# Maxima of six key chunks of the first attention unit, moved into the projection stage

## The chip, the cores and the metric

One core of a Trainium2 chip. The metric is the device time of one execution in microseconds (us), the median of several runs. Engines: PE (TensorE, products), DVE (VectorE), ACT (ScalarE), POOL (GpSimd), SP (SyncE, which here only issues DMAs). Line numbers are those of the kernel before.

## What is computed

One transformer layer on 4096 tokens of width 256, 16 heads of 16, causal with an ALiBi bias, then a mixture of 64 experts (8 chosen per token) with a shared expert. The change lies in the attention half:

```python
x = x + attn(layernorm(x), W_qkv, W_out)
# attn: q, k, v = split(x @ W_qkv);  s = q @ k.T / 4 - slope * |distance|, -inf above the diagonal
#       softmax(s) @ v, then @ W_out
x = x + moe(layernorm(x), ...)
```

## The kernel before

The tokens are cut into NB = 8 blocks of QB = 512. Four stages follow one another, each a block of five engine programs with a barrier behind it: `project`, `attend_and_route`, `experts`, `add_up`.

**`project`** runs over the eight blocks (`blocks`, the middle ones in a register loop). DVE takes the statistics of the next block (L569 to L574), ACT the root (`root_of`, L538), DVE normalises (L580); PE turns the block (L484), ACT copies it (`copy_turned`, L543). PE makes q and k in MC = 4 pieces of 128 rows (m = 0 to 3, two products each, L513), each into a PSUM bank of its own (`banks`), and v (L521). ACT copies a piece out (`whole`, L556), after the next block's root in its order. DVE cuts off its high bits (`parts`, L592), POOL subtracts for the low part (L477), SP stores both parts to HBM (L441). DVE copies v (L597), SP stores it (L444). The semaphore of each is waited on in program order: an engine stops at the first wait that isn't met.

**`attend_and_route`** works in units: a block of queries and a group of four heads (32 units). Unit 0 has all eight chunks of 512 keys. A softmax needs the maximum of each query's scores first: a tile is the scores of 128 queries of one head against one chunk, a product on PE (`tile_scores`, L895) and a maximum on DVE. A chunk has TB x HJ = 16 tiles; chunk 0 holds the diagonal, whose tiles are narrower and go through `diagonal_max` (L1251), which adds a mask.

For unit 0 this is a stage of its own, the lead: 64 pairs of tiles, alternating between two pairs of banks; PE waits until the pair before the last is taken. Then `split_top(0)` (DVE), `top_rows(0)` (PE), `copy_top(0)` (ACT) and `keep_top(0)` (SP, L832) write the maxima as further rows of the queries, on which unit 0's first scores wait. From then on PE and DVE make the maxima of the next unit between the score steps of this one, by tables computed ahead (`unit_tiles`, `tile_parts`); AHEAD = 4 steps' worth of unit 1's tiles come before the first score.

SP's order at the start of that stage: masks, eye, diagonal; the queries of unit 0 (`load_queries`, eight DMAs); eight chunks of keys (`load_keys`, eight DMAs a chunk: for each of two halves three of q or k parts and one of position rows); the unit rows (L841), seven constants (L842 to L848); queries of unit 1, three more chunks, six loads of values (`load_vals`, L825), queries of units 2 and 3; then `keep_top(0)`.

Of the kernel before, what the change touches and what calls it, by code (L numbers as in the profile page):

```python
# [29 lines left out]
F32 = mybir.dt.float32  # L30
# [262 lines left out]
K_KEPT = 11  # L293


def build(nc, x, w_qkv, w_out, gate_w, e_bias, w_packed, s_gate, s_up, s_down,
# [15 lines left out]
    with ExitStack() as kernel_scope:  # L312
# [17 lines left out]
        weights = sb(kernel_scope, "weights", [P, W_KEPT, W_ROW])  # L330
        w_in = [sem(kernel_scope, f"w_in{n}") for n in range(W_KEPT)]
        with ExitStack() as layer_scope:
            g_t = sb(layer_scope, "g_t", [P, DC, E])
            sg_t = sb(layer_scope, "sg_t", [P, DC, FS])
            su_t = sb(layer_scope, "su_t", [P, DC, FS])
            sd_t = sb(layer_scope, "sd_t", [P, FS // P, D])
            with ExitStack() as scope:
                project(nc, scope, sb, sem, x, w_qkv, gate_w, s_gate, s_up, s_down, c_ident, c_q_rows, c_k_rows,
                        q_rows_d, k_rows_d, qk_d, v_d, pair, single, mix, misc, ident, g_t, sg_t, su_t, sd_t)
            with ExitStack() as scope:  # L340
                attend_and_route(nc, scope, sb, sem, x, w_out, e_bias, q_rows_d, k_rows_d, c_masks, c_diagonal, c_eye, c_before,
                                 c_tri, c_slot, c_ids, c_spare, qk_d, v_d, slots_d, acc_d,
                                 pair, ring, mix, ident, g_t, sg_t, su_t, sd_t, keys, probs, queries, weights, w_in, w_packed)
# [19 lines left out]
def project(nc, scope, sb, sem, x, w_qkv, gate_w, s_gate, s_up, s_down, c_ident, c_q_rows, c_k_rows,  # L363
                        q_rows_d, k_rows_d, qk_d, v_d, pair, single, mix, misc, ident, g_t, sg_t, su_t, sd_t):
# [18 lines left out]
    banks = [single[0], single[1], mix, misc]  # L383
# [19 lines left out]
    rows_copied = sem(scope, "rows_copied")  # L403
    qk_stored = [sem(scope, f"qk_stored{m}") for m in range(MC)]
# [5 lines left out]
    def blocks(eng, body):  # L410

        body(0, 0, 0)
        body(1, 1, 0)
        with eng.Fori(1, NB // 2 - 1) as r:
            for half in range(2):
                body(2 * r + half, half, r)
        body(NB - 2, 0, NB // 2 - 1)
        body(NB - 1, 1, NB // 2 - 1)
# [5 lines left out]
    with nc.Block() as block:  # L424
        @block.sync
        def _(sp):
# [23 lines left out]

            sp.dma_start(q_rows_d, c_q_rows).then_inc(rows_copied, 16)
            sp.dma_start(k_rows_d, c_k_rows).then_inc(rows_copied, 16)
            for b in range(2):
                load(b + 2, b)
                body(b, b, 0)
            with sp.Fori(1, NB // 2 - 1) as r:
                for half in range(2):
                    load(2 * r + half + 2, half)
                    body(2 * r + half, half, r)
            for b in (NB - 2, NB - 1):  # L460
                body(b, b % 2, b // 2)
            for m in range(MC):
                sp.wait_ge(qk_stored[m], 16 * NB)
# [18 lines left out]
        def _(pe):  # L482
# [24 lines left out]

            def body(b, half, r):
                wait(pe, xt_copied, b + 1)
                for m in range(MC):  # L510
                    wait(pe, whole_done, MC * (b - 1) + m + 1)
                    for c in range(DC):
                        last = nc.tensor.matmul(banks[m][:], wq[:, c, m * P:(m + 1) * P], xn_t[:, half, c, :],  # L513
                                                start=(c == 0), stop=(c == DC - 1))
                    last.then_inc(qk_ready, 1)
                if follows(b):
                    turn_block(b + 1, 1 - half)
                wait(pe, v_copied, b)
# [4 lines left out]
                last.then_inc(v_ready, 1)  # L523
# [4 lines left out]
        def _(act):  # L528
# [19 lines left out]
            def body(b, half, r):  # L548
                if follows(b):
                    root_of(b + 1)  # L550
                for m in range(MC):
# [4 lines left out]
                    nc.scalar.activation(whole[:, m], banks[m][:], ACT.Copy, scale=scale).then_inc(whole_done, 1)  # L556
# [6 lines left out]
        def _(dve):  # L563
            dve.wait_ge(vpad_set, 4)

            def normalize(b, half, r):
                wait(dve, x_in[half], 16 * r + 16)
                for n in range(TB):
                    nc.vector.bn_stats(stats[:, n, :], xin[:, half, n, :]).then_inc(stats_done, 1)  # L569
# [4 lines left out]
                nc.vector.tensor_scalar_add(var_eps[:], meanvar[:, :, 1], EPS).then_inc(var_eps_done, 1)  # L574
                wait(dve, std_done, b + 1)
                nc.vector.reciprocal(rstd[:], std[:]).then_inc(rstd_done, 1)
                wait(dve, rstd_done, b + 1)
                wait(dve, xt_ready, b - 1)
                for n in range(TB):
                    nc.vector.tensor_scalar(xn[:, half, n, :], xin[:, half, n, :], meanvar[:, n, 0:1], rstd[:, n:n + 1],  # L580
                                            ALU.subtract, ALU.mult).then_inc(xn_done, 1)

            normalize(0, 0, 0)

            def body(b, half, r):
                if follows(b):
                    normalize(b + 1, 1 - half, r + half)
                for m in range(MC):
# [4 lines left out]
                                            ALU.bitwise_and).then_inc(high_done, 1)  # L593
                wait(dve, v_ready, b + 1)
# [3 lines left out]
                                      pair[1][:].rearrange("p a (n h w) -> p (a n) h w", h=H, w=HD)).then_inc(v_copied, 1)  # L598

# [3 lines left out]
def attend_and_route(nc, scope, sb, sem, x, w_out, e_bias, q_rows_d, k_rows_d, c_masks, c_diagonal, c_eye, c_before, c_tri,  # L603
                     c_slot, c_ids, c_spare, qk_d, v_d, slots_d, acc_d, pair, ring, mix, ident, g_t, sg_t, su_t, sd_t,
                     keys, probs, queries, weights, w_in, w_packed):
    masks = sb(scope, "masks", [P, 2, P], BF16)
    diagonal = sb(scope, "diagonal", [P, QB])
    eye = sb(scope, "eye", [P, HALF], BF16)
    vals = sb(scope, "vals", [P, V_KEPT, TB, HJ * VW])
    maxima = sb(scope, "maxima", [P, TB, HJ, NB])  # L610
# [71 lines left out]
    k_in = [sem(scope, f"k_in{n}") for n in range(K_KEPT)]  # L682
    v_in = [sem(scope, f"v_in{n}") for n in range(V_KEPT)]
    q_in = [sem(scope, f"q_in{n}") for n in range(QUERIES_KEPT)]
    rows_in = sem(scope, "rows_in")
    masks_in = sem(scope, "masks_in")
    diagonal_in = sem(scope, "diagonal_in")
# [96 lines left out]
    with nc.Block() as block:  # L784
        @block.sync
        def _(sp):
            sp.dma_start(masks[:], c_masks.bitcast(BF16)).then_inc(masks_in, 16)
            sp.dma_start(eye[:], c_eye.bitcast(BF16)).then_inc(masks_in, 16)
            sp.dma_start(diagonal[:], c_diagonal).then_inc(diagonal_in, 16)
# [46 lines left out]
            load_queries(0)  # L836
            for c in range(n_chunks(0)):
                load_keys(*chunks[c])
# [36 lines left out]
        def _(pe):  # L875
# [22 lines left out]
            def score_tile(v, t):  # L898
# [5 lines left out]
                if tile_place(v, t) >= RING:  # L904
                    pe.wait_ge(tiles_maxed, n_tiles(0) + tile_place(v, t) - RING + 1)
# [139 lines left out]
            for t in range(0, n_tiles(0), 2):  # L1045
# [3 lines left out]
                if t >= 4:  # L1049
                    pe.wait_ge(tiles_maxed, t - 2)  # L1050
# [196 lines left out]
        def _(dve):  # L1247
# [15 lines left out]
            def split_top(u):  # L1263

                dve.wait_ge(tiles_maxed, tiles_before[u + 1])
# [218 lines left out]
            dve.wait_ge(diagonal_in, 16)  # L1484
            for t in range(0, n_tiles(0), 2):
                r, n, j, hidden = tile_of(t)
                dve.wait_ge(lead_scored, t + 2)
                if r == 0:
                    for a in range(2):
                        diagonal_max(n, j + a, pair[t // 2 % 2][:, a, 0:QB - hidden]).then_inc(tiles_maxed, 1)  # L1490
                    continue
# [230 lines left out]
```

## Time and profile before

| | |
|---|---|
| median of 3 runs | 2353.66 us (2341.85 to 2357.69) |
| the profiled execution | 2346.77 us, span 2345.0 us |
| `project` | to about 121 us of the span |
| lead and top rows | to about 208 us |
| attention and routing | to about 2030 us |
| experts, adding up | to the end |
| PE / DVE / ACT / POOL busy, whole span | 88 / 72 / 56 / 26% |

Busy shares over the whole span mix the stages, so they are read by stretch. A timeline row gives the start, the length, the engine, the line, the operation with its tiles, and how many instructions it merges; in brackets how long the engine stood idle before it, and what released it. The length of a merged row runs from the first start to the last end. PE rows of fp32 products count two instructions for each product in the code.

### The profile page before, as it was taken

To read this page: it belongs to the slowest core of one execution; us is meant where nothing else is said; L and a number is where in the kernel's file an instruction comes from. 1 tells how busy PE (TensorE), PEld (TensorE's weight loads), DVE (VectorE), ACT (ScalarE), POOL (GpSimd) and SP (SyncE) were. 2 spreads that over 40 slices of the span, in tenths; PEclk is the share of its full clock that TensorE was granted. 3 is DMA by queue.
4 is the path that set the end of the run, shared out by engine and by line. 5 is a ranking of instruction groups with operands and counts; after the bars stand their busy time and mean duration, and the time that the engine had idled before them with its cause. 6 is when DMAs were issued, how large, how long until landed. Compare 5 with 4: busy or idle time off the path is not lost. (4 is left out here: it accounts for less than half of the span.)

```text
span 2345.0 us, 43472 instructions
## 1 busy us (share of the span) xinstructions
PE 2066.5 (88%) x16414; PEld 1027.0 (44%) x16414; DVE 1693.4 (72%) x3908; ACT 1314.0 (56%) x1640; POOL 600.8 (26%) x587
## 2 busy tenths in 40 slices
PE   6958999999999999999999999999999984387780
PEld 4513344334444444444444444444445553365660
DVE  3578999998999878978888888878877754122221
ACT  2202777877777777766767676666665641122230
POOL 2400111112000023000330023005023346566773
PEclk9955999999999999989999999999999987699995
DMA  6853344445222234222322233223232106299987
GB/s 211 319 120 94 124 143 136 133 145 164 71 60 68 71 98 120 67 55 70 100 74 65 56 98 79 55 76 89 62 93 49 49 19 234 73 221 217 178 152 244
DMA packets 212911, 266.89 MB, mean 114 GB/s; under 512 B 38147, under 2 KB 135085, under 8 KB 212689
## 3 DMA queue, kind: packets, MB, share of 16 engines
q1 hardware_dynamic: 171584, 200.36, 29.8%
q0 software_dynamic: 39440, 59.06, 10.8%
q10 hardware_dynamic: 1680, 4.72, 0.5%
q8 instruction: 130, 2.13, 0.4%
q14 instruction: 77, 0.62, 0.1%
HBM read 177.19 MB, written 119.72 MB: 127 GB/s over the span
## 5 line engine op out<-in xcount | busy, mean ns | idle before, releaser
L1099 ACT ACTIVATE probs<-pair 128x1024 f32<-128x1024 f32 (+3 forms) x1152 | 1094.8, 955 | 309.7 <-PE pair L918 227.2
L1260 DVE TENSOR_REDUCE maxima<-ring 128x1 f32<-128x512 f32 x1680 | 1061.8, 683 | 144.1 <-PE ring L895 140.7
L934 PE MATMUL mix<-probs,vals 128*32 128x256 f32 (+3 forms) x8192 | 675.0, 401 | 0.6 <-ACT probs L1099 0.4
L895 PE MATMUL ring<-keys,queries 50*128 50x512 f32 (+3 forms) x2176 | 646.5, 481 | 29.2 <-DVE maxima L1260 15.0
L918 PE MATMUL pair<-queries,keys 58*128 58x512 f32 (+3 forms) x2304 | 558.9, 409 | 7.5 <-ACT gate_up L1140 4.0
L895 PEld LDWEIGHTS ring<-keys,queries 50*128 50x128 f32 x2176 | 264.7, 186 | 514.6 <-DVE maxima L1260 310.8
L1251 DVE CUSTOM_DVE_ANT_0 ring<-ring,diagonal 128x512 f32<-128x512 f32 x496 | 234.4, 513 | 97.8 <-PE ring L895 96.5
L934 PEld LDWEIGHTS mix<-probs,vals 128*32 128x32 f32 x8192 | 163.0, 108 | 309.5 <-issue 207.4
L1210 POOL DMA_INDIRECT slots<-rows,index x256 | 250.9, 980 | 163.1 <-DVE index L1463 88.1
L918 PEld LDWEIGHTS pair<-queries,keys 58*128 58x128 f32 x2304 | 259.4, 188 | 58.8 <-issue 34.0
L1658 POOL DMA_INDIRECT acc<-ye,slot_n x128 | 197.2, 1541 | 90.8 <-ACT ye L1616 65.1
L1224 POOL TENSOR_TENSOR total_in<-total,chosen 128x64 f32<-128x64 f32 x8 | 3.0, 374 | 835.5 <-DVE chosen L1426 835.5
L1631 DVE COPY slot_t<-pair 128x512 f32<-128x512 f32 x64 | 44.2, 691 | 126.5 <-PE pair L1566 126.5
L1578 PE MATMUL pair<-slot_t,weights 128*128 128x256 f32 x512 | 124.9, 388 | 0.0
L1566 PE MATMUL pair<-ident,slot_n 128*128 128x128 f32 x256 | 42.3, 290 | 91.1 <-DMA slot_n<-slots 90.9
L1185 POOL DMA_DIRECT2D slots<-empty x64 | 34.6, 541 | 326.9 <-PE pair L918 244.9
L1616 ACT ACTIVATE ye<-ring,slot_n 128x256 f32<-128x256 f32 x128 | 53.7, 471 | 91.4 <-DMA acc<-ye,slot_n 83.4
L1638 DVE TENSOR_TENSOR xhid<-pair,xsilu 128x256 f32<-128x256 f32 x64 | 27.2, 424 | 101.0 <-ACT xsilu L1608 99.1
L1578 PEld LDWEIGHTS pair<-slot_t,weights 128*128 128x128 f32 x512 | 94.7, 195 | 11.1 <-issue 0.4
L1107 ACT COPY top_out<-pair 8x512 f32<-8x512 f32 x32 | 18.4, 576 | 125.6 <-PE pair L970 125.6
L895 PE MATMUL pair<-keys,queries 50*128 50x512 f32 (+3 forms) x128 | 49.0, 767 | 38.9 <-DVE maxima L1492 18.7
L1608 ACT ACTIVATE xsilu<-pair 128x256 f32<-128x256 f32 x64 | 24.6, 384 | 99.7 <-PE pair L1578 99.7
(154 smaller groups left out, 1573.2 us busy)
## 6 DMA issues: line engine op xcount, KB each, us to landing
keys<-qk_parts SPq DMA_DIRECT2D x864, 64.0 KB
vals<-v_padded SPq DMA_DIRECT2D x144, 256.0 KB, 2.9
weights<-in_experts SPq DMA_DIRECT2D x64, 384.0 KB, 6.7
slots<-empty POOLq DMA_DIRECT2D x64, 324.0 KB, 2.8
slot_n<-slots SPq DMA_DIRECT2D x64, 324.0 KB, 3.6
qk_parts<-parts SPq DMA_DIRECT2D x32, 512.0 KB, 2.8
queries<-qk_parts SPq DMA_DIRECT2D x192, 64.0 KB
v_padded<-vpad SPq DMA_DIRECT2D x8, 1024.0 KB, 5.0
```

What stands on the lines that cost most here:

```text
L895: return nc.tensor.matmul(into[:, 0:QB - hidden], queries[rows, u % QUERIES_KEPT, l, n * P:(n + 1) * P], keys[rows, (chunks_before[u] + r) ...
L918: last = nc.tensor.matmul(into[:, a, 0:n], keys[rows, at, l, k % TB * P:(k % TB + 1) * P], queries[rows, u % QUERIES_KEPT, l, 0:n], start= ...
L934: last = nc.tensor.matmul(mix[VW * j:VW * (j + 1), first:end], vals[:, at, k % TB, VW * j:VW * (j + 1)], probs[:, i % PROBS, j, first:end] ...
L1099: nc.scalar.activation(probs[:, i % PROBS, 2 * l:2 * l + 2, 0:n], pair_of(("scores", u, i, l))[:, :, 0:n], ACT.Exp).then_inc(pair_taken, 1)
L1210: nc.gpsimd.indirect_dma_start(slots_d, bass.IndirectOffsetOnAxis(ap=index8[:, n, k:k + 1], axis=0), rows[:, b % 2, n, :], None, bounds_ch ...
L1251: return nc.vector.tensor_tensor_reduce(scores, scores, diagonal[:, 0:width], 1.0, LOWEST, ALU.add, ALU.max, maxima[:, n, j:j + 1, 0])
L1260: nc.vector.tensor_reduce(maxima[:, n, j:j + 1, r], tile_bank(v, t)[:, 0:QB - hidden], AX.X, ALU.max).then_inc(tiles_maxed, 1)
L1566: last = nc.tensor.transpose(pair[e % 2][:, 0, c * CAP + s * P:c * CAP + (s + 1) * P], slot_n[:, e % LOADS, s, c * P:(c + 1) * P], ident[:])
L1578: last = nc.tensor.matmul(pair[e % 2][:, 1, k * CAP:(k + 1) * CAP], weights[:, e % W_KEPT, first:first + FE], slot_t[:, e % 2, c, :], star ...
L1616: nc.scalar.activation(ye[:, e % 4, s, :], ring[:, e % 2, s * D:(s + 1) * D], ACT.Copy, scale=slot_n[:, e % LOADS, s, W_COL + e:W_COL + e ...
L1631: nc.vector.tensor_copy(slot_t[:, e % 2].rearrange("p c s -> p (c s)"), pair[e % 2][:, 0, :]).then_inc(slot_copied, 1)
L1658: nc.gpsimd.indirect_dma_start(acc_d[a], bass.IndirectOffsetOnAxis(ap=slot_n[:, e % LOADS, s, ID_COL:ID_COL + 1].bitcast(I32), axis=0), ye ...
```

## The change

`project` makes the maxima of LEAD_CHUNKS = 6 of unit 0's eight chunks, in blocks 2 to 7: block b works on chunk b - 2, sixteen tiles. Chunks 6 and 7 stay in the lead. For that:

- SP, behind block b's stores, loads chunk b - 1 (`load_lead`); with chunk 0 the queries of unit 0; behind the last block the chunks 6 and 7. The loads of unit 0's queries and keys leave the start of the next stage, and the diagonal mask moves ahead.
- The tiles use two banks, `mix` and `misc`; the four pieces of q and k share the other two, so piece m waits for the copy of piece m - 2 of the same block.
- PE issues a tile after each of the eight products of q and k, two after the turn, one after each piece of v, and two at the end. A tile waits for the maximum of the tile before the last.
- DVE takes a maximum after each statistic, after the variance, after the reciprocal, after each two normalisations, after each high part, two ahead of the copy of v and two behind it.
- The register loops of `project` are written out.

```diff
+LEAD_CHUNKS = NB - 2
+LEAD_TILES = LEAD_CHUNKS * TB * HJ
 ...
-    banks = [single[0], single[1], mix, misc]
+    banks = [single[0], single[1]]
+    lead_banks = [mix, misc]
 ...
+    def lead_tile(b, t):
+        return b - 2, t // HJ, t % HJ, t // HJ * P if b == 2 else 0
 ...
+            def load_lead(c):
+                if c == 0:
+                    sp.wait_ge(rows_copied, 32)
+                for m in range(MC):
+                    sp.wait_ge(qk_stored[m], 16 * (c + 1))
+                for a in range(2):
 ...
+                    for n, part in enumerate(K_PART):
+                        sp.dma_start(k_to[a * HALF + n * HD:a * HALF + (n + 1) * HD, c],
+                                     k_rows[part, 0, a, :, :, bass.ts(c, QB)]).then_inc(k_in[c], 16)
+                    sp.dma_start(k_to[a * HALF + QK_ROWS:a * HALF + TOP_ROW, c],
+                                 k_places[a, :, :, bass.ts(c, QB)]).then_inc(k_in[c], 16)
 ...
+            for b in range(NB):
+                if b + 2 < NB:
+                    load(b + 2, b % 2)
                 body(b, b % 2, b // 2)
+                if b:
+                    load_lead(b - 1)
+            load_lead(NB - 1)
 ...
+            def score_lead(b, t):
+                if b < 2:
+                    return
+                r, n, j, hidden = lead_tile(b, t)
+                if t == 0:
+                    pe.wait_ge(k_in[r], 16 * 2 * (len(K_PART) + 1))
 ...
+                count = TB * HJ * r + t
+                if count >= 2:
+                    pe.wait_ge(lead_maxed, count - 1)
+                rows = slice(j % 2 * HALF, j % 2 * HALF + TOP_ROW)
+                nc.tensor.matmul(lead_bank(b, t)[:, 0:QB - hidden], queries[rows, 0, j // 2, n * P:(n + 1) * P],
+                                 keys[rows, r, j // 2, hidden:QB], start=True, stop=True).then_inc(lead_scored, 1)
 ...
-                    wait(pe, whole_done, MC * (b - 1) + m + 1)
+                    wait(pe, whole_done, MC * b + m - 1)
                     for c in range(DC):
-                        last = nc.tensor.matmul(banks[m][:], wq[:, c, m * P:(m + 1) * P], xn_t[:, half, c, :],
+                        last = nc.tensor.matmul(banks[m % 2][:], wq[:, c, m * P:(m + 1) * P], xn_t[:, half, c, :],
                                                 start=(c == 0), stop=(c == DC - 1))
-                    last.then_inc(qk_ready, 1)
+                        if c == DC - 1:
+                            last.then_inc(qk_ready, 1)
+                        score_lead(b, DC * m + c)
 ...
-            load_queries(0)
-            for c in range(n_chunks(0)):
-                load_keys(*chunks[c])
 ...
-            for t in range(0, n_tiles(0), 2):
+            for t in range(LEAD_TILES, n_tiles(0), 2):
 ...
```

SP at the turn from one block to the next. Before (the program's second block, behind the first):

```order
L444 DMA v_padded<-vpad 128x4x512
L449 DMA xin<-in_L_attn_x 128x4x256
L441 DMA qk_parts<-parts 128x2x512 x4
L444 DMA v_padded<-vpad 128x4x512
```

After (block 2's stores, and what stands ahead of block 3's):

```order
L456 DMA qk_parts<-parts 128x2x512 x4
L459 DMA v_padded<-vpad 128x4x512
L485 DMA keys<-qk_parts 16x2x512 x3
L487 DMA keys<-k_rows 2x2x512
L485 DMA keys<-qk_parts 16x2x512 x3
L487 DMA keys<-k_rows 2x2x512
L464 DMA xin<-in_L_attn_x 128x4x256
```

The eight loads of a chunk (here chunk 1, for block 3) stand between a block's store of v and the next load of x.

DVE in one block. Before (the program's second block):

```order
L569 BN_STATS stats<-xin 128x6 x4
L572 BN_AGGR meanvar<-stats 128x2 x4
L574 TENSOR_SCALAR var_eps<-meanvar 128x4
L576 RECIPROCAL rstd<-std 128x4
L580 TENSOR_SCALAR xn<-xin,meanvar,rstd 128x256 x4
L592 TENSOR_SCALAR parts<-whole 128x512 x4
L597 COPY vpad<-pair 128x64x16
```

After (block 3, up to the reciprocal of the standard deviation):

```order
L644 BN_STATS stats<-xin 128x6
L639 TENSOR_REDUCE maxima<-mix 128x1
L644 BN_STATS stats<-xin 128x6
L639 TENSOR_REDUCE maxima<-ring 128x1
L644 BN_STATS stats<-xin 128x6
L639 TENSOR_REDUCE maxima<-mix 128x1
L644 BN_STATS stats<-xin 128x6
L639 TENSOR_REDUCE maxima<-ring 128x1
L649 BN_AGGR meanvar<-stats 128x2 x4
L651 TENSOR_SCALAR var_eps<-meanvar 128x4
L639 TENSOR_REDUCE maxima<-mix 128x1
L655 RECIPROCAL rstd<-std 128x4
```

The aggregation and the variance, which the root waits for, now stand behind four maxima.

SP at the start of `attend_and_route`. Before:

```order
L787 DMA masks<-c_masks 128x256
L788 DMA eye<-c_eye 128x64
L789 DMA diagonal<-c_diagonal 128x512
L804 DMA queries<-qk_parts 16x2x512 x3
L806 DMA queries<-q_rows 2x2x512
```

After:

```order
L886 DMA masks<-c_masks 128x256
L887 DMA eye<-c_eye 128x64
L936 DMA keys<-k_rows 8x11x512 x4
L937 DMA wo<-in_L_attn_W_out 128x2x256
```

The unit rows and constants, which stood behind 72 loads of queries and keys, now follow the first two loads; all that stands behind them up to `keep_top(0)` is as before.

## Rows read from the trace of the kernel before

**Rows 1.** Windows: stretch, length, busy by engine, PE clock, DMA share, GB/s

```profile
50.00:75.00 25.00, 25.00 (x87) 14.96 (x86) 17.02 (x50) 7.73 (x15) 10.85 (x8) 1.00 0.94 328
...
150.00:175.00 25.00, 17.57 (x46) 6.46 (x46) 25.00 (x23) 0.00 (x0) 0.00 (x0) 0.50 0.72 112
...
2080.00:2100.00 20.00, 13.48 (x68) 10.72 (x66) 4.89 (x9) 6.04 (x16) 14.71 (x10) 1.00 0.94 224
```

**Rows 2.** Timeline, PE in block 3 of project, to the next block's first products

```profile
59.63 3.60 PE L513 MATMUL ring<-xn_t,wq 128*128 128x512 f32 x8
...
66.49 1.04 PE L484 MATMUL pair<-ident,xn 128*128 128x128 f32 x8
...
67.37 3.62 PE L521 MATMUL pair<-wq,xn_t 128*128 128x256 f32 x16
...
70.82 3.60 PE L513 MATMUL ring<-xn_t,wq 128*128 128x512 f32 x8
```

**Rows 3.** Timeline, DVE, ACT and POOL in the same block

```profile
59.83 1.23 DVE L597 COPY vpad<-pair 128x1024 f32<-128x1024 f32 x1 [2.69 <-PE pair L521]
...
60.97 1.39 DVE L569 BATCH_NORM_STATS2 stats<-xin 128x6 f32<-128x256 f32 x4
...
63.08 1.08 ACT L556 ACTIVATE whole<-ring 128x512 f32<-128x512 f32 x2
...
63.38 1.38 DVE L580 TENSOR_SCALAR xn<-xin,meanvar,rstd 128x256 f32<-128x256 f32 x4
...
64.68 0.75 DVE L592 TENSOR_SCALAR parts<-whole 128x512 int32<-128x512 int32 x2
...
65.18 5.42 POOL L477 TENSOR_TENSOR parts<-whole,parts 128x512 f32<-128x512 f32 x4 [5.69 <-DVE parts L592]
...
65.61 1.23 DVE L592 TENSOR_SCALAR parts<-whole 128x512 int32<-128x512 int32 x1 [0.18 <-ACT whole L556]
```

**Rows 4.** Timeline, maxima on DVE (diagonal, pairs, single) and two tiles on PE

```profile
134.12 0.73 DVE L1251 CUSTOM_DVE_ANT_0 pair<-pair,diagonal 128x512 f32<-128x512 f32 x1
...
193.94 10.27 DVE L1492 TENSOR_REDUCE maxima<-pair 128x2 f32<-128x1024 f32 x9
...
213.69 4.87 DVE L1260 TENSOR_REDUCE maxima<-ring 128x1 f32<-128x512 f32 x8
...
240.39 0.50 PE L895 MATMUL ring<-keys,queries 50*128 50x512 f32 x2
```

**Rows 5.** Timeline, SP's issues (a store of v, first queries, chunk 0) and PE's first tiles

```profile
61.28 0.37 SPq L444 DMA_DIRECT2D v_padded<-vpad  x1
...
122.46 1.36 SPq L804 DMA_DIRECT2D queries<-qk_parts  x3
...
125.85 1.24 SPq L815 DMA_DIRECT2D keys<-qk_parts  x3
...
129.32 0.63 SPq L817 DMA_DIRECT2D keys<-k_rows  x1
...
131.53 1.22 PE L895 MATMUL pair<-keys,queries 50*128 50x512 f32 x4 [16.64 <-DMA keys<-k_rows]
```

**Rows 6.** Timeline, SP's unit rows, its last queries, the top rows; ACT's first exponentials

```profile
158.55 1.48 SPq L841 DMA_DIRECT2D keys<-k_rows  x4
...
192.84 0.28 SPq L806 DMA_DIRECT2D queries<-q_rows  x1
...
207.63 1.52 SPq L832 DMA_DIRECT2D queries<-top_out  x2
...
214.71 3.02 ACT L1099 ACTIVATE probs<-pair 128x1024 f32<-128x1024 f32 x3 [5.80 <-PE pair L924]
```

**Rows 7.** The clock: timeline of PE's first and last products; window 117 to 118

```profile
23.46 6.17 PE L513 MATMUL ring<-xn_t,wq 128*128 128x512 f32 x8 [1.10 <-ACT xn_t L543]
...
111.28 3.62 PE L521 MATMUL pair<-wq,xn_t 128*128 128x256 f32 x16
...
117.00:118.00 1.00, 0.00 (x0) 0.00 (x0) 0.00 (x0) 0.00 (x0) 0.00 (x0) 0.61 0.85 326
```

More of the change, by code:

```diff
@@ L363, in project @@
 def project(nc, scope, sb, sem, x, w_qkv, gate_w, s_gate, s_up, s_down, c_ident, c_q_rows, c_k_rows,
-                        q_rows_d, k_rows_d, qk_d, v_d, pair, single, mix, misc, ident, g_t, sg_t, su_t, sd_t):
+                        q_rows_d, k_rows_d, qk_d, v_d, pair, single, mix, misc, ident, g_t, sg_t, su_t, sd_t,
+            c_diagonal, keys, queries, diagonal, maxima, k_in, q_in, diagonal_in):
     MC = 2 * D // P
@@ L410, in blocks, with lead_bank @@
     def blocks(eng, body):
[L412 to L418, printed above, removed]
+        for b in range(NB):
+            body(b, b % 2, b // 2)
+    def lead_tile(b, t):
+        return b - 2, t // HJ, t % HJ, t // HJ * P if b == 2 else 0
+    def lead_bank(b, t):
+        return lead_banks[t % 2]
     def follows(b):
@@ L451, in _ @@
+            sp.dma_start(diagonal[:], c_diagonal).then_inc(diagonal_in, 16)
             sp.dma_start(q_rows_d, c_q_rows).then_inc(rows_copied, 16)
             sp.dma_start(k_rows_d, c_k_rows).then_inc(rows_copied, 16)
[L453 to L459, printed above, removed]
@@ L522, in body @@
                                                 wq[:, c, 2 * D:3 * D], start=(c == 0), stop=(c == DC - 1))
[L523 removed]
+                    if n == TB - 1:
+                        last.then_inc(v_ready, 1)
+                    score_lead(b, 10 + n)
+                for t in range(14, 16):
+                    score_lead(b, t)
             blocks(pe, body)
@@ L564, in _, with max_lead, take_stats, take_variance @@
             dve.wait_ge(vpad_set, 4)
[L566 to L569, printed above, removed]
+            def max_lead(b, t):
+                if b < 2:
+                    return
+                r, n, j, hidden = lead_tile(b, t)
+                if b == 2 and t == 0:
+                    dve.wait_ge(diagonal_in, 16)
+                dve.wait_ge(lead_scored, TB * HJ * r + t + 1)
+                scores = lead_bank(b, t)[:, 0:QB - hidden]
+                if b == 2:
+                    nc.vector.tensor_tensor_reduce(scores, scores, diagonal[:, 0:QB - hidden], 1.0, LOWEST, ALU.add,
+                                                   ALU.max, maxima[:, n, j:j + 1, 0]).then_inc(lead_maxed, 1)
+                else:
+                    nc.vector.tensor_reduce(maxima[:, n, j:j + 1, r], scores, AX.X, ALU.max).then_inc(lead_maxed, 1)
+            def take_stats(b, half, n):
+                if n == 0:
+                    wait(dve, x_in[half], 16 * (b // 2) + 16)
+                nc.vector.bn_stats(stats[:, n, :], xin[:, half, n, :]).then_inc(stats_done, 1)
+            def take_variance(b):
                 for n in range(TB):
```

101 lines of the change are left out of this document (68 added, 33 removed).

## The prediction

> **What bounds the kernel now.** I read the windows first, then the timeline of one block of `project`, then that of the stretch behind it. In `project` PE has no idle time: 25.00 of 25 us busy at clock 1.00, while VectorE (DVE) is busy 17.02 [rows 1]. A block takes 11.2 us, the distance of two first products [rows 2]. Its PE work is 16 instructions of 0.43 (eight products, each in two), eight transposes, and sixteen instructions of 3.62 together for v [rows 2]. Then comes the lead, the maxima of unit 0: DVE 25.00 of 25, PE 17.57 at clock 0.50 [rows 1]. It is bound by the maxima, 10.27 us for nine pairs, 1.14 a pair [rows 4], and ends at 204.2. Its 96 tiles of six chunks are what moves. The way back into attention is three steps: top rows, their copy, and `keep_top(0)`, which SP issues at 207.63; the first exponential starts at 214.71 [rows 6]. A fact easily missed: SP is busy issuing loads from 158.55 to 193.12 [rows 6], hidden behind the lead until now.
>
> **What leaves the lead.** Six of eight chunks: 48 of 64 pairs, about 48 x 1.14 = 55 us of DVE (less some for the narrow diagonal tiles), and the wait for queries and chunk 0 (122.46 to 131.53 [rows 5]).
>
> **What enters `project`, per block from block 2 on.** Sixteen tiles on PE (two in 0.50 at full clock [rows 4], so 0.22 apart) and sixteen maxima on DVE (eight in 4.87 [rows 4], 0.61 each). DVE busy would be 11.2 x 17.02/25 = 7.6 plus 9.8 = 17.4 us: already 6.2 above the present block, so DVE, not PE, is the floor. Four waits come on top. I follow a block from V, the end of the preceding block's copy of v.
>
> 1. *Keys.* SP issues chunk b-2 behind block b-1's store of v, and that store waits for the copy V. So: 0.1 for the semaphore (an estimate), 0.37 for the store [rows 5], eight loads in 4.10 (125.85 to 129.95) and landing 1.58 (to PE's start at 131.53) [rows 5]. First tile t0 at V + 6.2. It could have gone at V + 0.7, behind maximum 14 of the block before. Behind the waiting tile stands all of the block's PE work, and DVE stands at M0 (Mn is the maximum of tile n). The load of the v store (1 MB) may push the keys back by another 1 us.
> 2. *Clock.* PE has one product left at V and then idles about 6 us. After the last product (111.28 + 3.62 = 114.9) the granted clock was 0.61 in 117 to 118 [rows 7], so it fell from 2.4 to 1.2 GHz some 2.3 us into idleness: it will fall here in every block. At the first products it took 6.17 for eight against 3.60 later [rows 7, 2]: from half rate s = 5.1 us solves 6.17 = s + (8 - s/0.86) x 0.43 + 0.16, where 0.16 is what 3.60 has over 8 x 0.43. From t0 to t3 are three products (0.86) and three tiles (0.22), 3.24 at full and 6.5 at half rate, so 5.1 + 1.4/2 = 5.8. With the tile's own 0.4 and a semaphore (0.1, an estimate), and M3 (0.61): M3 ends at t0 + 6.9.
> 3. *The root in front of `whole`.* The product of m = 2 now takes the bank of m = 0, so waits for ScalarE's copy `whole`, and ScalarE has the next block's root ahead of it, whose variance stands behind M3. From the end of the statistics to the first copy is 62.36 to 63.08, and the copy 0.6 [rows 3]; then a product and t4: M4 starts 2.8 behind M3 where DVE alone would need 0.6. M5 follows a product and a tile later (1.1), M6 and M7 each 1.3 (0.61 and two normalisations of 0.345 [rows 3]): M7 starts 6.5 behind M3.
> 4. *The port between DVE and GpSimd.* The third high part takes 1.23, not 0.37, and ends 0.3 behind a GpSimd subtraction of 1.36 [rows 3]. The maxima between the high parts read PSUM and may pass; each further high part still waits: 0.1 + 1.36 + 0.3 = 1.75. From M7's start: 0.61 + 0.4 + 3 x 1.75 + three maxima 1.83 + copy 1.23 = 9.35. Without that wait it would be 2.1 less.
>
> Sum: 6.2 + 6.9 + 6.5 + 9.35 = 28.95, so 29 us for a block of 11.2.
>
> Row 1 bears on term 2: PE at 13.48 of 20 kept clock 1.00 in the experts, and at 17.57 of 25 stayed at 0.50 in the lead [rows 1]. The same 70% stays where it was. I take the first branch, since each block begins with close products that lift the clock; the sum is then +58 us. The Trainium skill, *TensorE: Matmul & The Clock Gate*, section "A second HAM failure mode: psum-queue depth-cycling", says that small idle times while PE cycles through PSUM banks make the clock swing, and cost throughput though the median product is fast. That speaks against this change; by it the sum would lie towards +110, the price of rival 2, and no row here shows two banks in turn at full clock.
>
> **The whole stretch.** Before, V of block 2 is 61.06 [rows 3], so V of block 1 is 49.9; the bank change delays block 1 by 0.7 (its m = 2 waited for nothing): 50.6. Block 2 needs queries too, sixteen issues in 7.5 [rows 5]: t0 at 50.6 + 0.5 + 7.5 + 1.6 = 60.2, and V = 60.2 + 6.9 + 6.5 + 9.35 - 1 (the widest diagonal maxima take 0.73 [rows 4], the narrow ones less than a plain one; an estimate) = 82. Four blocks of 28.95 give 197.8. Block 7 has no root or statistics: t7 at t0 + 5.8 + 4 x 1.08, M7 0.5 later, so 6.2 + 10.6 + 9.35 = 26.1 and V = 223.9. SP then stores v and issues two chunks (0.5 + 8.2), and with 0.5 for the change of stage attention starts at 233.1.
>
> Now the lead that is left costs 2.8 (until the masks have landed and a first pair is scored, an estimate from the issues and landing above) + 16 x 1.14 + 3.4 (204.2 to 207.63) = 24.5. But SP must first issue masks and eye (0.9, two issues of 0.4) and the chain that took 158.55 to 193.12, 34.6 [rows 6]: `keep_top(0)` goes at 233.1 + 35.5 = 268.6, so the 11 us by which the loads outlast the lead are a new wait. Unit 1's first sixteen tiles run meanwhile, so the first exponential follows at once: 1.5 issue, 1.6 landing, 0.8 scores (an estimate): 272.5 against 214.7. **Shift +58 us.** Attention then has the same order and tables; the deleted register loops of `project` cost nothing visible, as PE has no gap there, and I count them zero. The constants moved to the outer scope change no traffic.
>
> The profiled execution took 2346.8 (span 2345.0 and 1.8 around it): 2405. The median of the runs shown is 6.9 above it, so 2412 on that basis; I name 2408.
>
> **Rivals.**
> 1. *Forecast*, 62%: 2408, bounded by small terms: tiles' weight loads not hidden (0.3 a tile where PE paces, +9 in all), or landing 1 us later (+6).
> 2. *The clock stays at 1.2 GHz* through blocks 2 to 7, 12%: products 1.72, tiles 0.43, so t0 to M3's end 7.7, to M7 10.3, and 13.2 to V: 37.4 a block, 8.5 more, six blocks +52: 2460. For it: the 70% of the lead at 0.50. Against: the products are close together once freed, as at the start of `project`.
> 3. *Milder*, 13%: PE's clock does not fall (-2.6 a block) and the maxima between the high parts let GpSimd finish (-2.1): six blocks -28: 2380. For it: the trace has no high part separated by a PSUM read.
> 4. *Not slower*, 11%: the chunk is there when the block asks. If the keys land within 0.7 us of V instead of 6.2, the 5.5 us go and PE never idles long enough, another 2.6: 20.9 a block, -48: 2360. It decides at M14: a landing before that costs nothing. Against it the order: the loads stand behind a store that waits for V.
> 5. *Faster*, 2%: no wait but DVE's 17.4 a block, and SP's chain shortened: V of block 7 near 153, first exponential near 202 by SP's chain, -13, still under 1%.
>
> About 1% (23 us) is what a measurement of this kernel can tell from no change. Cases 1 and 2 are slower by more, 3 lies at the edge (4 of its 13 within), 4 is within, half of 5 faster: faster 0.01, same 0.17, slower 0.82. Range 2370 to 2450: it holds case 1, case 3 and halfway to case 2, and leaves out about 2 in 10.
>
> **What would show it.** Right: in `project` blocks of 27 to 31 us from block 3 on; PE's first tile of a block released by the DMA of keys; clock 0.50 at each block's start and 1.00 later; the copy `whole` of m = 0 behind the root; high parts over 1 us; `keep_top(0)` released by nothing, right behind the last queries load, some 10 us after ScalarE's copy of the top. Wrong: blocks near 21 us (case 4) with tiles waiting on maxima only, clock 1.00 throughout (3) or 0.50 throughout (2), or a `keep_top` that waits for the top, in which case SP's chain was not the bound and 10 us fall away. A change of the time in attention or the experts would contradict the claim that only the first 275 us change.

## The result, and the profile after

| | before | after |
|---|---|---|
| median | 2347.97 us (2341.85 to 2357.69) | 2448.60 us (2445.57 to 2454.54) |
| ratio | | 1.042, 95% interval 1.0375 to 1.0465 |
| profiled execution | 2346.77, span 2345.0 | 2450.68, span 2448.9 |
| `project`, mean distance of two copies of v (blocks 2 to 7) | 11.05 us | 36.2 us |
| masks issued (start of attention's stage) | 121.11 | 277.81 |
| first exponential | 214.71 | 318.44 |

Medians are of four executions each. Ratios leave out an execution that lies over 1.5% above the fastest of its kernel; that concerns two of the twelve of pairs_early_norm below, with which its ratio of means would be 0.998, and none of any other kernel.

The kernel became 4.2% slower: about 100 us where 58 were forecast. All of it lies ahead of the first exponential, which comes 103.7 us later: six blocks of `project` cost 150.6 more, the end of `project` 6 more (its last loads), and the lead with its way back 53 less.

The windows of after that answer to [rows 1] (stretch, length, busy by engine in the order PE, weight loads, DVE, ACT, POOL, then PE clock, DMA share, GB/s):

```profile
100.00:125.00 25.00, 16.82 (x50) 7.55 (x49) 15.64 (x31) 3.38 (x6) 5.07 (x4) 0.96 0.39 139
125.00:150.00 25.00, 20.80 (x27) 6.70 (x28) 8.61 (x22) 2.37 (x5) 0.00 (x0) 0.50 0.08 25
```

PE, which had 25.00 of 25 busy in `project`, now waits; and from 125 to 150 it is busy 20.80 us but at clock 0.50, with 27 instructions where before there were 87. DVE is idle most of that time.

PE in blocks 3 and 4 of after, timeline (start, length, engine, line, operation, count, then the idle time ahead and what ended it). L557 is a tile, L565 a product of q and k. It answers to [rows 2]:

```profile
94.61 0.79 PE L557 MATMUL mix<-keys,queries 50*128 50x512 f32 x1 [7.42 <-DMA keys<-k_rows]
...
103.57 1.13 PE L565 MATMUL ring<-xn_t,wq 128*128 128x512 f32 x2 [2.00 <-ACT whole L616]
104.62 0.50 PE L557 MATMUL mix<-keys,queries 50*128 50x512 f32 x1
...
106.11 0.49 PE L557 MATMUL ring<-keys,queries 50*128 50x512 f32 x1
...
127.08 0.79 PE L557 MATMUL mix<-keys,queries 50*128 50x512 f32 x1 [7.78 <-DMA keys<-k_rows]
...
129.81 0.79 PE L557 MATMUL ring<-keys,queries 50*128 50x512 f32 x1
...
138.17 2.07 PE L565 MATMUL ring<-xn_t,wq 128*128 128x512 f32 x2 [2.12 <-ACT whole L616]
```

Blocks 3 to 6 have two waits each, one of 7 us for the keys and one of 2 us for ScalarE's copy; block 7, which has no root to make, has only the first. A tile and the product behind it take 1.49 us at full clock (104.62 to 106.11) and 2.73 at half (127.08 to 129.81). The forecast had 1.08 and 2.15.

DVE in the same two blocks: the aggregation behind M3, M7, the third and fourth high part (L691), the copy of v. It answers to [rows 3]:

```profile
102.22 0.37 DVE L649 BATCH_NORM_AGGREGATE meanvar<-stats 128x2 f32<-128x6 f32 x4
...
109.60 0.69 DVE L639 TENSOR_REDUCE maxima<-ring 128x1 f32<-128x512 f32 x1
...
112.78 1.10 DVE L691 TENSOR_SCALAR parts<-whole 128x512 int32<-128x512 int32 x1
...
114.41 1.11 DVE L691 TENSOR_SCALAR parts<-whole 128x512 int32<-128x512 int32 x1
...
117.63 1.21 DVE L699 COPY vpad<-pair 128x1024 f32<-128x1024 f32 x1
...
136.70 0.49 DVE L649 BATCH_NORM_AGGREGATE meanvar<-stats 128x2 f32<-128x6 f32 x4
...
149.18 0.69 DVE L639 TENSOR_REDUCE maxima<-ring 128x1 f32<-128x512 f32 x1 [1.39 <-PE ring L557]
...
157.77 1.22 DVE L699 COPY vpad<-pair 128x1024 f32<-128x1024 f32 x1
```

The clock in windows of 3 us, two of block 3 and those of block 4, which answer to [rows 7]:

```profile
96.00:99.00 3.00, 3.00 (x4) 0.79 (x3) 1.30 (x4) 0.00 (x0) 0.00 (x0) 0.50 0.10 35
99.00:102.00 3.00, 2.57 (x6) 0.66 (x4) 1.61 (x4) 0.00 (x0) 0.00 (x0) 0.99 0.00 0
...
120.00:123.00 3.00, 0.00 (x0) 0.00 (x0) 0.37 (x2) 0.00 (x0) 0.00 (x0) 0.99 1.01 351
123.00:126.00 3.00, 0.00 (x0) 0.00 (x0) 0.00 (x0) 0.00 (x0) 0.00 (x0) 0.50 0.41 115
...
132.00:135.00 3.00, 3.00 (x4) 0.79 (x3) 1.03 (x2) 0.00 (x0) 0.00 (x0) 0.50 0.00 0
135.00:138.00 3.00, 1.05 (x2) 0.28 (x1) 1.27 (x6) 0.57 (x2) 0.00 (x0) 0.50 0.01 3
...
150.00:153.00 3.00, 3.00 (x14) 1.93 (x14) 2.02 (x5) 1.01 (x1) 1.98 (x2) 0.96 0.15 57
```

In block 3 it is back 4.5 us behind the first tile and stays. In block 4 it falls from 2.4 to 1.2 GHz in the wait for the keys, is still low at the root's gap, and comes back only at 150, some 23 us behind the block's first tile. The length of a block follows it: behind their first tiles blocks 3 to 6 spent 4.5, 23.2, 11.0 and 20.6 us at 1.2 GHz, and they took 32.0, 40.1, 34.8 and 38.2 us.

SP in after, at a turn between blocks and at the way back into attention, with ScalarE's copy of the top rows and the first exponential; it answers to [rows 5, 6]:

```profile
86.93 0.36 SPq L459 DMA_DIRECT2D v_padded<-vpad  x1
87.46 2.87 SPq L485 DMA_DIRECT2D keys<-qk_parts  x3
...
277.81 0.37 SPq L886 DMA_DIRECT2D masks<-c_masks  x1
...
313.83 0.28 SPq L904 DMA_DIRECT2D queries<-q_rows  x1
314.15 1.51 SPq L930 DMA_DIRECT2D queries<-top_out  x2
...
304.35 0.57 ACT L1202 COPY top_out<-pair 8x512 f32<-8x512 f32 x1 [49.40 <-PE pair L1065]
...
318.44 2.17 ACT L1194 ACTIVATE probs<-pair 128x1024 f32<-128x1024 f32 x2 [12.21 <-PE pair L1019]
```

`keep_top(0)` goes right behind the last queries load, 9.2 us after ScalarE has the top rows. The later `keep_top`s stand 104.7, 104.6 and 104.7 us behind those of before (400.73 against 296.04, 483.64 against 379.00, 566.64 against 461.97): the first stages set the whole difference.

### The profile page after: what moved, and what is told of

Same layout as the page of the kernel before. It is cut to its first block and busy times, and to the rows that moved or that the text cites. A ratio compares the mean times of both kernels' runs of the same rounds, so it can differ in the third digit from the quotient of the medians.

```text
span 2448.9 us, 43303 instructions
## 1 busy us (share of the span) xinstructions
PE 2130.5 (87%) x16414; PEld 1042.6 (43%) x16414; DVE 1702.3 (70%) x3948; ACT 1314.5 (54%) x1640; POOL 598.0 (24%) x587
## 3 DMA queue, kind: packets, MB, share of 16 engines
q8 instruction: 131, 2.15, 0.4%
## 5 line engine op out<-in xcount | busy, mean ns | idle before, releaser
L1280 POOL DMA_DIRECT2D slots<-empty x64 | 34.7, 542 | 310.8 <-PE pair L1013 243.6
L565 PE MATMUL ring<-xn_t,wq 128*128 128x512 f32 x128 | 95.7, 857 | 11.7 <-ACT whole L616 10.6
L513 POOL TENSOR_TENSOR parts<-whole,parts 128x512 f32<-128x512 f32 x32 | 40.7, 1276 | 218.6 <-DVE parts L691 218.6
```

The costliest lines, as they stand in the source:

```text
L565: last = nc.tensor.matmul(banks[m % 2][:], wq[:, c, m * P:(m + 1) * P], xn_t[:, half, c, :], start=(c == 0), stop=(c == DC - 1))
```

## The experiments

Ratios are to the kernel before, measured on the same chip. "Block" is the mean distance of two copies of v from block 1 to 7, "first exp." the start of the first exponential, both in the profiled execution (in the kernel before 11.05 and 214.71 us). queries_behind and tile_price have one execution each and no ratio.

| kernel | block, us | first exp., us | median, us | ratio (95%) |
|---|---|---|---|---|
| after | 36.2 | 318.44 | 2448.60 | 1.0420 (1.0375 to 1.0465) |
| warm_wait | 32.0 | 292.13 | 2435.01 | 1.0364 (1.0331 to 1.0397) |
| root_behind | 33.4 | 299.35 | 2433.38 | 1.0332 (1.0292 to 1.0372) |
| loads_ahead | 25.3 | 247.33 | 2382.95 | 1.0128 (1.0093 to 1.0163) |
| ahead_root_behind | 21.8 | 227.10 | 2360.72 | 1.0009 (0.9979 to 1.0038) |
| ahead_root_top | 23.1 | 228.82 | 2360.85 | 1.0007 (0.9983 to 1.0031) |
| pairs | 19.6 | 206.47 | 2343.24 | 0.9986 (0.9954 to 1.0017) |
| pairs_early_norm | 19.3 | 204.91 | 2346.98 | 0.9955 (0.9919 to 0.9990) |
| loads_only | 11.6 | 221.05 | 2361.21 | 1.0042 (1.0013 to 1.0070) |
| first_chunk_early | 11.05 | 208.05 | 2342.41 | 0.9964 (0.9935 to 0.9992) |

### The wait for the keys: loads_ahead and warm_wait

loads_ahead moves the loads of a chunk ahead of the block's stores:

```diff
+                if b:
+                    load_lead(b - 1)
                 body(b, b % 2, b // 2)
-                if b:
-                    load_lead(b - 1)
```

> The changed kernel with one move: SP issues the keys of a chunk ahead of the stores of the following block, so a block earlier than they are used. Theory (the keys' wait, and the clock that falls in it, make the blocks long): first tiles no longer wait on keys, no idle of 7 us, clock 1.00 through the blocks; a block is 0.7 to the first tile, 5.5 to the fourth maximum (tile step 1.48 as the changed kernel's trace shows at full clock), 7.4 to the eighth, 9.2 to the copy of v, 23 us against 36; keep_top(0) near 224 against 314, total 2350 to 2370. Rival (waiting tile by tile between two banks keeps PE at 1.20 GHz whatever the keys do): blocks near 32, total near 2410. Rival (the loads only move the wait to another place, DMA being the bound): blocks stay above 33, total above 2420.

Two thirds of the loss went (1.042 to 1.0128), but blocks 3 to 6 took 25.7 to 27.4 us, not the 23 expected, and the whole 2382.95, not 2350 to 2370. From block 3 on no first tile waited for keys. PE (timeline) shows what is left:

```profile
78.26 0.49 PE L557 MATMUL ring<-keys,queries 50*128 50x512 f32 x1
80.75 1.13 PE L565 MATMUL ring<-xn_t,wq 128*128 128x512 f32 x2 [2.00 <-ACT whole L616]
81.80 0.49 PE L557 MATMUL mix<-keys,queries 50*128 50x512 f32 x1
82.22 2.03 PE L565 MATMUL ring<-xn_t,wq 128*128 128x512 f32 x2
```

The 2-us gap at the root is followed by a fall of the clock: 1.13 for a product before and just behind it, 2.03 from 82.22 on. The same happens in blocks 3 to 6, behind the gap or still in it. Block 7 has no root and no such gap; its clock stays at 1.00 and it takes 20.7 us. So the wait costs more than its length: 27.3 us against 20.7 in blocks 4 to 6, for 2.0 to 2.1 us of waiting.

warm_wait keeps PE busy in the wait for the keys with eight (in block 2 thirteen) products whose result the first tile overwrites:

```diff
+                if t == 0:
+                    for n_warm in range(8 if b > 2 else 13):
+                        nc.tensor.matmul(lead_bank(b, t)[:], wq[:, 0, 0:P], xn_t[:, b % 2, 0, :], start=True, stop=True)
                     pe.wait_ge(k_in[r], 16 * 2 * (len(K_PART) + 1))
```

> The changed kernel, in which PE makes eight products of no use (thirteen in block 2) into the bank of the first tile while it waits for the keys; the keys come as late as before. Theory (the clock falls in the idle time and costs some 6 us a block): granted clock 1.00 at the first tiles, blocks near 30 in place of 36, total near 2415. Rival (the gaps between tiles hold the clock down): the clock falls behind the useless products too, total within 10 us of 2448.

The clock holds through that wait and falls at the next one (windows):

```profile
84.00:90.00 6.00, 6.00 (x15) 2.66 (x14) 0.00 (x0) 0.00 (x0) 0.00 (x0) 1.00 0.90 276
96.00:99.00 3.00, 1.10 (x3) 0.34 (x3) 1.09 (x6) 1.18 (x3) 0.00 (x0) 0.99 0.00 0
99.00:108.00 9.00, 9.00 (x12) 2.74 (x12) 3.48 (x9) 1.19 (x2) 0.00 (x0) 0.50 0.00 0
```

So in block 3 PE was at full clock until the root's gap, and at half rate for the 9 us of the window behind it. Blocks 3 and 5, where the clock was low that long, took 34.7 and 34.8 us; in block 6 it stayed at 1.00 through the same gap, and the block took 29.9, the 30 that were expected. The whole was 0.6% shorter where 33 us were expected; as the intervals of 1.0364 and 1.0420 overlap, the blocks show the gain and the medians do not.

### The root in front of the copies: root_behind and ahead_root_behind

Both put the next block's root behind the second copy; the second also has the loads ahead.

```diff
-                if follows(b):
-                    root_of(b + 1)
                 for m in range(MC):
 ...
                     nc.scalar.activation(whole[:, m], banks[m % 2][:], ACT.Copy, scale=scale).then_inc(whole_done, 1)
+                    if m == 1 and follows(b):
+                        root_of(b + 1)
```

> Only ScalarE's order changes: the next block's root stands behind the second copy of a block's first four, no longer ahead of the first. Theory A (the root in front of the copies makes PE stand for 2 us, and that second idle time lets the clock fall again, which costs more than the 2 us): the wait of PE's product for `whole` goes, the clock comes back about 5 us behind each first tile and stays, blocks of 30 us in place of 36.2: about 2415. Theory B (the wait for the keys alone puts the clock to half rate for the whole block, as the last block of the changed kernel, which has no root, took 35.0 us too): blocks of 34 to 35, about 2440.

33.4 us a block lies between the theories, nearer to B. The root's wait is gone, yet the clock, low from the wait for the keys, comes back late all the same. Windows of its block 4, whose first tile started at 126.27:

```profile
126.00:129.00 3.00, 2.73 (x4) 0.79 (x4) 1.03 (x2) 0.00 (x0) 0.00 (x0) 0.50 0.50 171
...
138.00:141.00 3.00, 3.00 (x6) 0.89 (x6) 1.74 (x5) 0.60 (x1) 0.00 (x0) 0.83 0.01 3
```

12 to 13 us at half rate here, with PE busy in every window; in block 6 the clock was back 5 us behind the first tile, and the block took 30.05 us, as theory A had it, against 34.3 in block 4. Either gap alone can lose the clock, and how long it stays lost differs from block to block.

> The loads of a chunk stand ahead of the block's stores (as in loads_ahead) and the root behind the second copy. Theory A (the wait for the keys and the root are together all that a block takes beyond its work): PE never idles for over 1 us, clock 1.00 from the second to the last block, blocks of 20.7 us (the one block without a root in loads_ahead), the last copy of v near 175 against 200.6 there: 2357. Theory C (the tiles' exposed weight loads or the clock pace the block even then): blocks of 24 to 27, 2370 to 2383.

Theory A holds from block 3 on: the blocks took 20.5, 20.9, 20.9, 20.8 and 20.7 us, and 2360.72 us is level with the kernel before. Block 2 still waited 2.24 us for its keys; the clock fell behind that wait, and the block took 26.9 us. The windows of blocks 4 to 6:

```profile
100.00:125.00 25.00, 24.24 (x66) 10.10 (x65) 20.67 (x42) 4.80 (x8) 5.08 (x4) 1.00 0.68 214
125.00:150.00 25.00, 24.22 (x65) 10.14 (x65) 20.54 (x47) 4.42 (x8) 5.09 (x4) 1.00 0.48 154
```

PE is busy 24 of 25 us at clock 1.00, DVE 21: the block is now paced by its work. The two waits, with the clock that they cost, are nearly the whole loss: of the 103.7 us at the first exponential 12.4 are left (227.10 against 214.71), and the ratio is not told apart from 1. Half of those 12.4 are block 2's 6 us. A sum from the rows says why there was no gain even so: a chunk moved saves 8 x 1.14 = 9.1 us of lead [rows 4] and costs 20.8 - 11.2 = 9.6 in `project`.

### The price of a tile: tile_price

The kernel before, its blocks written out, with six tile-shaped products (no maximum, their result is overwritten) in each of four blocks:

```diff
+                return {3: 1, 4: 1, 5: 6 * (m == MC - 2) * c, 6: 2 * c}.get(b, 0)
 ...
+                        for _ in range(tiles(b, m, c)):
+                            if b == 4:
+                                pe.wait_ge(xt_copied, b + 1)
+                            nc.tensor.matmul(banks[m + 1][:], queries[0:50, 0, 0, 0:P],
+                                             keys[0:50, 0, 0, :], start=True, stop=True)
```

> The kernel before with its blocks written out, and six small products (50 rows, as a tile, no maximum, output overwritten) added to blocks 3 to 6, where PE is the bound without idle time: block 3 one behind each of the first six products, block 4 the same with a met wait in front of each, block 5 all six in a row, block 6 two behind each second product. Prediction's price (0.22 a tile): each of the four blocks 11.2 + 1.3 = 12.5. Exposed weight loads at each change between a product and a tile (what the changed kernel's 1.48 for a product and a tile suggests, 0.62 a tile): block 3 14.9, block 4 the same, block 6 about 13.7, block 5 near 12.7.

The copies of v (timeline, DVE):

```profile
59.97 1.23 DVE L605 COPY vpad<-pair 128x1024 f32<-128x1024 f32 x1 [2.77 <-PE pair L526]
74.90 1.22 DVE L605 COPY vpad<-pair 128x1024 f32<-128x1024 f32 x1 [3.27 <-PE pair L526]
89.83 1.22 DVE L605 COPY vpad<-pair 128x1024 f32<-128x1024 f32 x1 [3.27 <-PE pair L526]
102.81 1.23 DVE L605 COPY vpad<-pair 128x1024 f32<-128x1024 f32 x1 [3.27 <-PE pair L526]
116.58 1.23 DVE L605 COPY vpad<-pair 128x1024 f32<-128x1024 f32 x1 [3.27 <-PE pair L526]
```

Against 11.2 without: 14.93 singly (0.62 a tile), 14.93 with a wait that is already met (it costs nothing), 12.98 in a row (0.30 each) and 13.77 in pairs (0.43 each). These are distances in one execution, at clock 1.00. The weight loads (timeline) suggest why:

```profile
75.65 0.18 PEld L519 LDWEIGHTS ring<-keys,queries 50*128 50x128 f32 x1 [0.76 <-issue]
76.08 0.30 PEld L512 LDWEIGHTS ring<-xn_t,wq 128*128 128x128 f32 x2 [0.24 <-issue]
...
93.07 0.19 PEld L512 LDWEIGHTS mix<-xn_t,wq 128*128 128x128 f32 x1 [0.24 <-issue]
...
94.87 1.22 PEld L519 LDWEIGHTS ring<-keys,queries 50*128 50x128 f32 x6 [0.76 <-issue]
```

Between products of one kind a load follows the last by 0.24 + 0.19, inside the product's 0.43. Ahead of a tile the load starts 0.76 behind the one before, when the product has ended: so it seems that at each change of kind one load of about 0.19 lies open, two for a single tile. 0.22 + 2 x 0.19 = 0.60 fits the 0.62, and 0.22 + 0.19 = 0.41 the 0.43 of a tile in a pair. A tile differs from the products in its rows (50 against 128) and in its number format (one instruction each, where a product has two); which of the two opens the load was not told apart.

### SP's chain: queries_behind and ahead_root_top

```diff
+            keep_top(0)
             load_queries(2)
             load_queries(3)
-            keep_top(0)
```

> The changed kernel, in which SP issues the queries of units 2 and 3 behind keep_top(0) in place of ahead of it. Theory (SP's loads end later than the lead, so they bound keep_top(0)): it goes at 307.4 in place of 314.2, 6.8 us earlier, as ScalarE's copy of the top ends at 304.9; total near 2442. Rival (the top bounds it): no change.

From the masks to `keep_top(0)` it took 27.5 us (282.61 to 310.11) in place of 36.3, so the loads were the bound. The whole of its one execution, 2468.91 us, says nothing on the whole time: its masks went 4.8 us later, and the lead it had at unit 1 was lost again in the later units, at a mean clock of 0.914 over the whole span against 0.923.

> As ahead_root_behind, and SP issues keep_top(0) ahead of the queries of units 2 and 3. If SP's chain of loads is what the first scores wait for: some 6 to 8 us less than ahead_root_behind, so about 2350, within 1% of the kernel before. If the top rows themselves are the bound by then: no change against ahead_root_behind.

The step from the last copy of v to `keep_top(0)` shrank from 43.0 us (179.78 to 222.81) to 35.6 (187.41 to 222.97), but the two ratios are equal. 7 us are no more than these intervals tell apart, and its profiled execution lost as much elsewhere: the clock fell in three blocks of `project`, which took 24 us in place of 20.8, and in attention from 330 to 350. What the move is worth on the whole time is open.

### Loads without maxima: loads_only and first_chunk_early

loads_only is the kernel before with all the loads of unit 0 in `project`; first_chunk_early loads only the queries (ahead of block 3's stores) and chunk 0 (behind block 6's); `load_lead` here takes 0 for the queries and 1 for the chunk.

```diff
+                if b == 3:
+                    load_lead(0)
                 body(b, b % 2, b // 2)
+                if b == 6:
+                    load_lead(1)
```

> The kernel before, with one part of the change alone: the keys and the queries of unit 0 are loaded in project (each chunk a block behind its stores), all maxima stay in the lead. Theory (the maxima and their waits are what costs; the loads alone save the wait of the lead's start): the lead starts near 124 in place of 131.5, project hardly longer, SP's chain of 35 us hidden behind the lead of 71 us: total 5 to 8 us under before. Rival (the DMA queues of project are full, 0.94 busy in the trace of before, and 0.5 MB more a block lengthens it): project 4 to 8 us longer, total as before or above.

Slower by 0.4%, as the rival had it. Per block SP now issues eight loads on top of five stores and the load of x; blocks take 11.6 us, and DVE's statistics wait for x (2.64 us at 75.56; in that block before has no such wait). The DMA share is 1.00 and 1.02 from 50 to 100, where it was 0.94 and 0.91, so SP's order and full DMA queues are not told apart. The last two chunks stand in front of the stage's end, so the masks go at 135.37 against 121.11.

> The kernel before, in which `project` only loads the queries of unit 0 (ahead of block 3's stores) and chunk 0 of the keys (behind block 6's stores), and the next stage loads chunks 1 to 7. No maxima move. If the wait for queries and chunk 0 at the start of the lead (122.46 to 131.53) is all that it takes away: the lead starts 6 to 8 us earlier, and the whole is 6 to 8 us (0.3%) shorter than before. Rival: SP's issues push the stores of blocks 3 and 6 back and PE waits there: no difference.

0.36% faster, as expected. The first pair of the lead starts at 124.30, not 131.53 [rows 5], and `keep_top(0)` goes at 200.97, not 207.63 [rows 6].

### Tiles in pairs: pairs and pairs_early_norm

pairs is ahead_root_top with two tiles behind each second product and each second piece of v. pairs_early_norm also puts DVE's statistics, variance and normalisations ahead of the maxima of tiles 2 to 5.

```diff
-                        score_lead(b, DC * m + c)
+                    for c in range(DC):
+                        score_lead(b, DC * m + c)
 ...
-                    score_lead(b, 10 + n)
+                    if n % 2:
+                        score_lead(b, 9 + n)
+                        score_lead(b, 10 + n)
```

> ahead_root_top with the tiles two by two behind each second product (and behind each second piece of v) in place of one behind each product. By tile_price a tile costs PE 0.43 us in pairs against 0.62 singly, 14 such tiles a block: up to 2.7 us of PE less, until VectorE's 17.5 us of work a block are the bound. Theory (PE's change between products and tiles paces the block of 20.8): blocks of 18.5 to 19.5, 8 to 13 us less than ahead_root_top: about 2350. Rival (VectorE and GpSimd's port pace it already): blocks stay at 20.5 or more, 2360.

> As pairs, and VectorE takes the four statistics with two maxima between them, then the variance, two maxima, the reciprocal, and the normalisations two and two ahead of the maxima of tiles 4 and 5. In pairs the turn of the next block waited 1.42 us for the normalisations. Theory: that wait goes, blocks of 20.5 us become 19 to 19.5, the whole 5 to 8 us shorter than pairs: about 2337, 0.5% below the kernel before. Rival (VectorE's maxima pace the block and PE then waits for them instead): blocks stay at 20 or more, 2343.

pairs: 18.3 to 20.5 us a block. In blocks 2 to 6 the turn waits 1.3 to 1.4 us for a normalisation. In blocks 2 and 3 the clock stays, and they take 18.4 and 19.0; in blocks 4 to 6 it falls behind that wait, the first products of v run slow, and they take 20.5 (timeline, PE):

```profile
137.61 1.09 PE L520 MATMUL pair<-ident,xn 128*128 128x128 f32 x8 [1.42 <-DVE xn L664]
...
139.06 3.56 PE L578 MATMUL pair<-wq,xn_t 128*128 128x256 f32 x8
...
143.04 2.00 PE L578 MATMUL pair<-wq,xn_t 128*128 128x256 f32 x8
```

With the early normalisation the turn no longer waits; blocks of 18.1 and 18.4 stand beside some of 20 in which the clock still fell, though PE had no idle time over 0.9 us there. This is the one form of the change whose ratio ends below 1 (0.9955, the interval just short of it), a gain too small to be firm. It is not told apart from pairs, nor from first_chunk_early, which moves no maximum: first exponentials at 204.91, 206.47 and 208.05 leave 1.6 and 3.1 us to the maxima moved.

## Why the prediction held in sign and missed in size

The mechanism was right in kind: two waits, one for keys that stand behind the store of v, one for the root, in blocks 3 to 6, a clock lost in waiting, and SP's chain as a new wait. What was mis-sized is the block: 29 us forecast, 36.2 measured. That 2448.60 still lies inside the range of 2370 to 2450, by 1.4 us, is luck: the range had taken in half the way to rival 2, and the forecast's own steps do not lead there. By these steps (V is the end of the preceding copy of v):

| step | forecast | block 3 | block 4 |
|---|---|---|---|
| 1, V to the first tile | 6.2 | 7.8 | 8.2 |
| 2, to the end of M3 | 6.9 | 7.6 | 9.6 |
| 3, to the start of M7 | 6.5 | 7.4 | 12.5 |
| 4, to the end of the copy of v | 9.35 | 9.2 | 9.8 |
| sum | 28.95 | 32.0 | 40.1 |

1. *Keys.* Right in kind (each first tile is released by the DMA of keys), 1.6 to 2.0 short: the eight issues took 5.5 and 6.2 us, not 4.10. In block 3 the first three, right behind the store of v, took 2.87, where [rows 5] has 1.24. The prediction had named 1 us for this and left it out of the sum.
2. *Clock.* The step that failed. It took 5.1 us at half rate from the start of the program [rows 7] as the price in each block. That was the lower end: 4.5 us in block 3, 23.2 in block 4, 11.0 and 20.6 in blocks 5 and 6. And it charged the fall only once, though step 3 has a second gap: in block 5 the clock had come back before that gap and fell again behind it.
3. *Root.* The wait of 2.0 to 2.1 us is there, but it was counted as a delay of its own length. loads_ahead and warm_wait show that it takes the clock too, in most blocks.

   In both steps the tile was priced at 0.22; singly it costs 0.62, and 1.0 at half rate (2.73 - 1.72). The bound named for it was 0.3 more a tile; it is 0.4, and more at half rate.
4. *Port.* Right: 9.2 and 9.8, with high parts of 1.10 and 1.11, which end 0.28 us behind a subtraction of GpSimd (113.88 behind 113.60, 115.52 behind 115.24).

The lead's end and SP's chain were right: masks to `keep_top(0)` 36.3 us against 35.5 forecast, stage start 44.7 us later than forecast, first exponential 45.9. Nearly all of the miss is in the blocks: the last copy of v ends at 267.0, 43.1 later than forecast. Attention did not change.

Of the rivals, the second (clock at half rate throughout, 37.4 us a block, 2460) came nearer than the forecast (2408), though its mechanism holds only in part, since each block ends at full clock. The Trainium skill, *TensorE: Matmul & The Clock Gate*, section "A second HAM failure mode: psum-queue depth-cycling", on which the sum would have gone towards +110, describes throughput lost to a clock that swings with small idle times. The trace agrees in part: the first exponential came 103.7 us later, and in loads_ahead a 2-us gap made a block of 20.7 one of 27.3; but the longest idle time of a block of the changed kernel is the 7 us for the keys.

Rival 4 (keys in time, 20.9 us a block, 2360) did not occur here. loads_ahead makes its condition true from block 3 on and gives 2383, as this rival left the root's gap at its own length; 20.8 us a block and 2360.7 need the root moved too.

On tiles, the Trainium skill, *TensorE: Matmul & The Clock Gate*, part "Packing small matmuls", section "The mechanism", says that a weight load is pulled ahead of a running product where their row groups do not conflict or where it goes to the background weight buffer, and in its list of what overlaps that it does so only where the row groups differ. The trace of tile_price agrees with the list at a change between a product on 128 rows and a tile on 50, where the load came 0.76 us behind the one before; it differs from the list for products on 128 rows and tiles on the same 50 rows one after another, whose loads were hidden (0.24 + 0.19 us inside a product's 0.43; 0.30 us a tile in sixes).

## What to carry to other kernels

Price a wait of the tensor engine with the clock that it loses, at every gap, not at the longest alone, and take the return of the clock as a range. Before moving work into a stage, compare what it frees with what it adds there when nothing waits: here 9.1 us a chunk against 9.6, so that the best removal of waits alone ended level (1.0009), and only with tiles in pairs did maxima moved bring the first exponential ahead of that of before (206.47 against 214.71). Group small products of one kind: a tile cost 0.62 us singly, 0.43 in pairs, 0.30 in sixes.

## What the hardware showed that was not expected

- An idle gap of 2.00 us on PE was followed by a fall of the granted clock to 0.50 with products running again (80.75 to 82.22 in loads_ahead); the gaps of 2.00 in block 3 of after (to 103.57) and of 1.99 in block 6 of warm_wait (to 198.86) were not.
- Back at work without a gap, the clock took from 5 us (block 6 of root_behind) to 13 us (block 4) to return. What decides it stays open. In ahead_root_top it also fell in three blocks, without an idle time over 0.9 us on PE, whose code and order were those of ahead_root_behind, where it stayed at 1.00. So the clock can be lost without either of the two waits, too.
- A met semaphore wait in front of a small product cost nothing (14.93 us a block with and without).
